# A four-block kernel: fp32 values in attention 0, expert weights prepared and loaded earlier, FFN weights quantised in the expert stage

**Profiler page.** How to read it: one execution, slowest core, us unless ns; L and a number is a source line. 1 busy time by engine, 2 the same in 40 slices (tenths; PEclk the granted TensorE clock), 3 DMA queues, 4 the chain that set the end, 5 groups by cost and what they waited for, 6 DMA issues and landing times. The chain is left out here.

```text
span 1196.6 us, 30461 instructions
## 1 busy us (share of the span) xinstructions
PE 1045.4 (87%) x9431; PEld 876.7 (73%) x9437; DVE 801.0 (67%) x1923; ACT 573.8 (48%) x1328; POOL 447.1 (37%) x554
## 2 busy tenths in 40 slices
PE   5778888589999899999999999996498998995957
PEld 4556666478888788888888888885387888982324
DVE  3699999487676545544454554444689898855958
ACT  1756667257676433333333333331244654545974
POOL 1467777306656200000000000002865687613757
PEclk9899999799999999999999999999599999997979
DMA  4245554538888442222112222203442426100004
GB/s 159 81 143 170 170 169 130 160 104 254 237 250 242 140 90 53 53 53 52 41 46 53 53 53 53 53 26 108 118 132 69 79 81 145 56 1 1 1 1 141
DMA packets 141374, 120.21 MB, mean 100 GB/s; under 512 B 73184, under 2 KB 129760, under 8 KB 141168
## 3 DMA queue, kind: packets, MB, share of 16 engines
q1 hardware_dynamic: 133104, 95.53, 29.2%
q0 software_dynamic: 7472, 22.20, 5.9%
q10 hardware_dynamic: 720, 1.47, 0.3%
HBM read 56.90 MB, written 46.73 MB: 87 GB/s over the span
## 5 line engine op out<-in xcount | busy, mean ns | idle before, releaser
L1860 ACT ACTIVATE e_h<-e_psH,e_b 128x256 f32<-128x256 f32 x440 | 182.9, 471 | 322.8 <-PE e_psH L1817 225.6
L1817 PE MATMUL e_psH<-eT,W_all 128*128 128x256 f16 x2640 | 301.8, 275 | 15.1 <-PEq L527 6.1
L1833 PE MATMUL e_psY<-W_all,e_h 128*128 (+1 forms) x2640 | 297.0, 273 | 0.0
L1817 PEld LDWEIGHTS e_psH<-eT,W_all 128*128 (+1 forms) x2640 | 260.0, 99 | 48.2 <-issue 12.6
L1833 PEld LDWEIGHTS e_psY<-W_all,e_h 128*128 128x128 f16 x2640 | 258.3, 98 | 29.9
L1392 POOL MEMSET a_top<- 128x256 f32 x1 | 0.3, 312 | 425.6 <-POOLq L1617 425.6
L1968 DVE TENSOR_TENSOR e_h<-e_h 128x512 f16<-128x512 f32 x220 | 152.8, 694 | 7.6
L1966 DVE CAST e_h<-e_h 128x512 f16<-128x512 f32 x220 | 95.1, 432 | 75.7 <-ACT e_h L1860 72.6
L1977 DVE SCALAR_TENSOR_TENSOR e_y_out<-e_psY,e_b 128x256 f32<-128x256 f32 x110 | 41.5, 418 | 132.2 <-PE e_psY L1833 130.6
L1423 POOL DMA_INDIRECT a_y_exp<-y_dram,pos x64 | 62.7, 980 | 62.5 <-DVE xall L1535 52.2
L1794 POOL DMA_INDIRECT xs_dram<-e_rows,e_idx x64 | 74.1, 1157 | 26.4 <-issue 17.1
(11 more groups left out here) (225 smaller groups left out, 1786.5 us busy)
## 6 DMA issues: line engine op xcount, KB each, us to landing
stage<-in_w SPq DMA_DIRECT2D x36, 512.0 KB, 4.2
y_dram<-e_y_out SPq DMA_DIRECT2D x55, 256.0 KB, 2.2
xs_dram<-zero SPq DMA_DIRECT2D x32, 312.0 KB
a_x_in<-in_x SPq DMA_DIRECT2D x32, 128.0 KB, 2.0
a_x_res<-in_x SPq DMA_DIRECT2D x32, 128.0 KB, 2.2
x_dram<-a_x_out SPq DMA_DIRECT2D x32, 128.0 KB, 3.1
xs_dram<-a_xs SPq DMA_DIRECT2D x32, 128.0 KB, 1.7
e_rows<-xs_dram POOLq DMA_DIRECT2D x8, 512.0 KB, 5.2
```

The lines of the kernel that those rows point to most:

```text
L1817: last = nc.tensor.matmul(psH[u][:, k * SLOT:(k + 1) * SLOT], flatW[:, bass.ds(e * 4096 + ((m * 2 + wh) * 1024 + f * P), P)], xT[:, four, ...
L1833: last = nc.tensor.matmul(psY[par][:, r * D:(r + 1) * D], h16[:, par, hh, f * SLOT + r * P:f * SLOT + (r + 1) * P], flatW[:, bass.ds(e * 4 ...
L1860: nc.scalar.activation(h32[:, u % 2, k * SLOT:(k + 1) * SLOT], psH[u][:, k * SLOT:(k + 1) * SLOT], ACT.Relu, bias=b1[:, bass.ds(e * FC + 2 ...
```

**Old kernel.**

| What | Value |
|---|---|
| Measured time, median of 3 | 1206.51 us (1203.2 to 1209.85) |
| Profiled execution, its own time | 1198.22 us |
| Span in the profile | 1196.6 us |
| TensorE busy (matmul) | 1045.4 us, 87% |
| VectorE busy | 801.0 us, 67% |
| ScalarE busy | 573.8 us, 48% |
| GpSimd busy | 447.1 us, 37% |
| DMA | 120.21 MB, mean 100 GB/s |

**Task.**

```python
x = x + xattn0(layernorm(x), ctx)      # 8 heads, 64 keys, swishmax:
    # xe = logits * exp(logits - max);  attn = xe / (sum |xe| + 1);  out = attn @ values
x = x + moe(layernorm(x))              # a shared expert and the 2 best of 8, 256 -> 1024 -> 256
x = x + xattn1(layernorm(x), ctx)      # 16 heads of 16, softmax
x = x + ffn(layernorm(x))              # 256 -> 704 -> 256, silu(gate) * up
    # w_gate, w_up, w_down: scale = max |w| along a row / 127; w = clip(round(w / scale)) * scale
```

**Modification.**

- **Attention 0, values.** The transposed probabilities are copied once, in fp32, and the table U is kept in fp32; four fp32 matmuls replace twelve fp16 ones a tile, and VectorE's low half of the probabilities is gone.
- **The shared expert's first four pieces** are loaded and split in the preparation of attention 0 (ScalarE first, GpSimd in between), no longer in its first four tiles.
- **Sixteen other pieces** are loaded in fp32 during steps 6 to 21 of attention 0, into their own places in `W_all`; the expert stage splits them from there. The turned loads of the experts' first four tiles are issued in the last steps of attention 0, which is now written out step by step for all 32 tiles.
- **Experts.** The 16 shared tiles and the first 12 routed ones are written out. The scatter uses four buffers of two tiles, loads two groups ahead and takes its indices without a copy.
- **FFN weights** are loaded, scaled, rounded, widened and stored during the routed tiles, in places that are no longer used; attention 1 only turns them, from step 9.

```diff
+AHEAD_PIECES = tuple(range(REST[1], EARLY)) + tuple(range(14, FIRST_PIECES[2]))
...
+                for k, piece in enumerate(FIRST_PIECES):
+                    sp.dma_start(raw[k], d["w"][piece * P:(piece + 1) * P, :]).then_inc(pieces_loaded, 16)
...
+                act.wait_ge(pieces_loaded, 64)
+                for k in range(4):
+                    nc.scalar.activation(raw[k], raw[k], ACT.Copy, scale=XS).then_inc(pieces_high, 1)
+                for k, piece in enumerate(FIRST_PIECES):
+                    act.wait_ge(pieces_high, 4)
+                    nc.scalar.activation(W_all[:, piece, 0, :], raw[k], ACT.Copy).then_inc(pieces_high, 1)
...
-                        nc.scalar.activation(U[:, b, 2 * x:2 * x + 2, 0, :], bank[:, :].rearrange("p (k d) -> p k d", d=D),
-                                             ACT.Copy, scale=XS).then_inc(hi_done, 1)
+                        nc.scalar.activation(U[:, b, 2 * x, :], bank[:, 0:D], ACT.Copy).then_inc(hi_done, 1)
...
+                if L == 0 and b >= 1:
+                    for k in {1: (0, 1), 2: (2,), 3: (3,)}[b]:
+                        pool.wait_ge(pieces_high, 5 + k)
+                        nc.gpsimd.tensor_tensor(W_all[:, FIRST_PIECES[k], 1, :], raw[k], W_all[:, FIRST_PIECES[k], 0, :],
+                                                ALU.subtract).then_inc(pieces_low, 1)
...
-                        nc.vector.scalar_tensor_tensor(out=U[:, b, 2 * x:2 * x + 2, 1, :],
-                                                       in0=bank[:, :].rearrange("p (k d) -> p k d", d=D), scalar=XS,
-                                                       in1=U[:, b, 2 * x:2 * x + 2, 0, :],
-                                                       op0=ALU.mult, op1=ALU.subtract).then_inc(lo_done, 1)
+                        nc.vector.tensor_copy(U[:, b, 2 * x + 1, :], bank[:, D:2 * D]).then_inc(lo_done, 1)
...
-        FIRST = 12
+        FIRST = NT if first else 12
...
-                skewed(sp, NT, FIRST, [(0, load), (5, load_res), (0, load_piece), (0, clear), (7, store_x), (8, store_n)])
+
+                def load_turned(i, par):
+                    if isinstance(i, int) and NT - AHEAD <= i:
+                        k = i - (NT - AHEAD)
+                        if k == 0:
+                            for h in range(2):
+                                sp.wait_ge(st_s[h], AHEAD * 16)
+                        sp.dma_start_transpose(env["eT"][:, k, :].rearrange("p (c t) -> p c t", t=SLOT),
+                                               d["xs"][k * SLOT:(k + 1) * SLOT, :]).then_inc(env["ld_eT"][k], 16)
+                flat = W_all[:, :, :, :].rearrange("p n h c -> p (n h c)").bitcast(F32)
+
+                def load_ahead(t, _):
+                    if 6 <= t < 6 + len(AHEAD_PIECES):
+                        n = AHEAD_PIECES[t - 6]
+                        sp.dma_start(flat[:, n * 1024:(n + 1) * 1024], d["w"][n * P:(n + 1) * P, :]
+                                     ).then_inc(env["pieces_ahead"], 16)
+                skewed(sp, NT, FIRST, [(0, load), (5, load_res), (0, clear), (7, store_x), (0, load_ahead), (8, store_n),
+                                       (4, load_turned)])
...
-                for k in range(AHEAD):
-                    sp.dma_start_transpose(env["eT"][:, k, :].rearrange("p (c t) -> p c t", t=SLOT),
-                                           d["xs"][k * SLOT:(k + 1) * SLOT, :]).then_inc(env["ld_eT"][k], 16)
...
-                    for ph, uh in ((0, 0), (0, 1), (1, 0)):
-                        off = ((b * NU + u) * 2 + uh) * D
-                        last = nc.tensor.matmul(psO[par % ob][:, 0:D], pT[:, par, ph, u * P:(u + 1) * P], U[:, bass.ds(off, D)],
-                                                start=u == 0 and ph == 0 and uh == 0, stop=u == NU - 1 and ph == 1)
+                    last = nc.tensor.matmul(psO[par % ob][:, 0:D], pT[:, par, u * P:(u + 1) * P],
+                                            U[:, bass.ds((b * NU + u) * D, D)], start=u == 0, stop=u == NU - 1)
...
-                nc.scalar.activation(pT[:, par, 0, :], psP[:, :], ACT.Copy, scale=PS).then_inc(p_hi, 1)
+                nc.scalar.activation(pT[:, par, :], psP[:, :], ACT.Copy).then_inc(p_hi, 1)
...
-            def p_low(i, par):
-                dve.wait_ge(p_hi, i + 1)
-                nc.vector.scalar_tensor_tensor(out=pT[:, par, 1, :], in0=psP[:, :], scalar=PS, in1=pT[:, par, 0, :],
-                                               op0=ALU.mult, op1=ALU.subtract).then_inc(p_lo, 1)
 
...
-            run([(0, load)], {1: [load_params], 2: [load_late], 8: [load_weights], 19: [turn_row], 27: [store_weights],
-                              29: [turn_weights]})
-            sp.wait_ge(ps_["row_ready"], 48)
+            run([(0, load)], {1: [load_params], 2: [load_late], 8: [turn_row], 9: [turn_weights]})
+            sp.wait_ge(ps_["row_ready"], 16)
...
-                {1: [masks_first], 12: [weight_maxima(0)], 14: [weight_maxima(1), sigmoid], 15: [weight_maxima(2)],
-                 16: [weight_scales], 17: [weight_inverses], 10: [mask_high(1)], 18: [mask_high(2)], 26: [mask_high(3)]})
+                {1: [masks_first], 14: [sigmoid], 10: [mask_high(1)], 18: [mask_high(2)], 26: [mask_high(3)]})
...
-        FIRST = 8
+        FIRST = SHARED
...
+            def load_ffn():
+                sp.wait_ge(y_ready, SHARED)
+                for g in range(2):
+                    sp.dma_start(gu[g]["raw"][:, 0:IC - 1, :], d["wgu"][g][0:(IC - 1) * P, :].rearrange("(c p) h -> p c h", p=P)
+                                 ).then_inc(f_loaded, 16)
+                    sp.dma_start(gu[g]["raw"][0:TAIL, IC - 1, :], d["wgu"][g][(IC - 1) * P:INTER, :]).then_inc(f_loaded, 16)
+                sp.dma_start(down_raw, d["wd"].rearrange("(m p) i -> p m i", p=P)).then_inc(f_loaded, 16)
+                sp.dma_start(clip[:, :], d["clip"]).then_inc(f_loaded, 16)
...
+            def store_ffn():
+                sp.wait_ge(f_wide, 7)
+                for g in range(2):
+                    sp.dma_start(d["wi"][g][0:(IC - 1) * P, :].rearrange("(c p) h -> p c h", p=P),
+                                 gu[g]["wide"][:, 0:IC - 1, :]).then_inc(f_stored, 16)
+                    sp.dma_start(d["wi"][g][(IC - 1) * P:INTER, :], gu[g]["wide"][0:TAIL, IC - 1, :]).then_inc(f_stored, 16)
+                sp.dma_start(d["wdi"].rearrange("(m p) i -> p m i", p=P), down_wide).then_inc(f_stored, 16)
+                for m in range(DC):
+                    sp.dma_start(d["dsc"][0:1, m * P:(m + 1) * P].rearrange("o p -> p o"), dsc[:, m:m + 1]
+                                 ).then_inc(f_stored, 16)
...
+            def load_rows(g):
+                k = g % NB
+                if g >= NB:
+                    pool.wait_ge(scattered[k], 2 * SG * 16 * (g // NB))
+                pool.dma_start(rows[:, SG * k:SG * (k + 1), :],
+                               d["xs"][g * SG * P:(g + 1) * SG * P, :].rearrange("(k p) c -> p k c", p=P)
+                               ).then_inc(ld_row[k], 16)
+
+            def scatter(g):
+                k = g % NB
+                wait_apart(pool, env["passed"], ld_row[k], 16 * (g // NB + 1))
+                for n in range(2 * SG):
                     nc.gpsimd.indirect_dma_start(
-                        out=d["xs"][:, :], out_offset=bass.IndirectOffsetOnAxis(ap=idx[:, par, k:k + 1], axis=0),
-                        in_=rows[:, SG * par + k // 2, :], in_offset=None).then_inc(scattered[par], 16)
-            skewed(pool, NT // SG, 4, [(0, load_rows), (1, scatter)])
+                        out=d["xs"][:, :], out_offset=bass.IndirectOffsetOnAxis(ap=flat[:, g * 2 * SG + n:g * 2 * SG + n + 1], axis=0),
+                        in_=rows[:, SG * k + n // 2, :], in_offset=None).then_inc(scattered[k], 16)
+            groups = NT // SG
+            for g in range(groups + 2):
+                if g < groups:
+                    load_rows(g)
+                if g >= 2:
+                    scatter(g - 2)
...
+                    n = REST[k] + t
+                    if n in AHEAD_PIECES:
+                        act.wait_ge(env["pieces_ahead"], 16 * len(AHEAD_PIECES))
+                        if t >= 1:
+                            act.wait_ge(w_lo[k], t)
+                        raw = flatW[:, n * 2048:(n + 1) * 2048].bitcast(F32)
+                    else:
+                        act.wait_ge(ld_w[k], 16 * sum(REST[k] + j not in AHEAD_PIECES for j in range(t + 1)))
+                        raw = stage[:, k, :]
+                    nc.scalar.activation(stage[:, k, :], raw, ACT.Copy, scale=XS).then_inc(w_hi[k], 1)
...
+            def round_gate_up(g):
+                def body():
+                    act.wait_ge(f_scaled, 3)
+                    for c in range(IC):
+                        hgt = height(c)
+                        nc.scalar.activation(gu[g]["int8"][0:hgt, c, :], gu[g]["raw"][0:hgt, c, :], ACT.Copy,
```

(130 more changed lines are left out.)

134 lines of the change are left out of this document (25 added, 109 removed).

**After the run.** Change in run time: -2.3%.

The kernel after takes 1177.27 us, the median of 4 runs (1175.94 to 1178.18). The kernel before, in the same rounds, took 1204.86 us (4 runs, 1198.43 to 1209.85). The ratio is 0.977, 95% interval 0.9743 to 0.9798, so 27.6 us less.

A forecast was written before the change was run, and what follows sets the result against it. The prediction took VectorE to bound attention 0, with TensorE next. Its terms, 8 + 5 + 5 - 2 + 4 = 20 us off 1206.5, with a little more from the clock, gave 1185 us, range 1165 to 1202.

The forecast's parts named there:

- VectorE sets the pace of attention 0, and fp32 values relieve it: Attention 0: VectorE is busy 4.77 of 4.95 us a tile; dropping the low half of the probabilities takes 0.68 us off it.
- The forecast price of TensorE with fp32 values: Attention 0: TensorE comes next, its busy time rising from 4.07 to about 4.5 us; 4.55 us a tile, 0.4 less.
- A 512 KB load in a tile makes it 4.8 us: Attention 0: in sixteen of 32 tiles a weight load adds about 2 us to 2.8 of DMA time; gain 0.1 at most.
- a forecast of 8: Attention 0 as a whole: 16 tiles gain 0.4 us each and 16 gain 0.1 each, 8 us.
- Turned loads in the drain: 5 us: End of attention 0: turned loads of the experts' first tiles, issued after the last store, move into the drain; 5 us gained.
- Fewer pieces and an earlier scatter: 5 us: Fewer pieces beside bias loads and first expert tiles, less ScalarE and GpSimd work in first attention tiles, earlier scatter: 5 us.
- Preparing four pieces delays the tables by 2 us: Preparation of attention 0: preparing four weight pieces there delays the tables, a loss of 2 us.
- FFN weights: 4 us in attention 1, slack in the expert stage: Attention 1 loses the FFN maxima and casts, 4 us gained; in the expert stage every engine but TensorE has slack.

**Why the time came out as forecast, and which steps did not.**

The measured gain is 27.6 us of 1204.9; the forecast sum was 20. The time, forecast at 1185 us, came out at 1177.3; the mechanism behind it was right only in part, and some errors cancelled.

**The main cause.** About half of the gain comes from two parts that belong together: attention 0 is written out, and half of the expert weights are loaded during it. Both together on the kernel before, with the loop of the shared tiles written out too, give 14.3 us. Writing out attention 0 alone gives 6.4 us there; its looped tiles fall from 4.97 to 4.59 us, and part of that is lost again where the routed tiles wait for the last split weights (9.23 us). With the sixteen pieces of 512 KB put back into the expert stage, the kernel after takes 1187.55 us instead of 1177.27, 10.3 us more: the DMA engines are then full beside the shared tiles (share 1.02), and the first routed tile waits 8.48 us for the last split piece instead of 1.98. Third are the turned loads of the first expert tiles: put back behind the last store they cost 7.7 us.

**"VectorE sets the pace of attention 0, and fp32 values relieve it": the first half fits the trace, the second is wrong.** In the loop of before VectorE was busy 28.86 us of 30 and, over 80 us, shows no wait for another engine. But with the fp32 values alone, the loop kept, it was busy 25.77 us, the pace stayed at 4.98 us a tile and the time at 1203.7 us against 1204.28. TensorE had risen from 24.61 to 27.59 us of 30, and VectorE now waited for ScalarE in every tile, so the load had moved and the pace had not. In after, the fp16 pairs put back cost 1.8 us by the medians, no more than the runs differ among themselves. What the forecast overlooked is the loop. The 0.4 us a tile that it gave to the values came from writing the loop out, and the trace of before had shown it: its first tiles, written out already and with the same fp16 values, followed each other every 4.55 us; the steps of 4.63 and 5.31 us in turn began where the loop began. The forecast price of TensorE with fp32 values, 4.55 us a tile, was right for the written-out form: 4.52.

The Trainium skill, in "Runtime: NRT & Kernel Launch", section Instruction fetch mechanics, names the taken branch as a reason to prefer full unrolling. Here a turn of the loop, two tiles, cost 9.9 - 2 x 4.55 = 0.8 us. On VectorE 0.3 us of it is idleness that no engine explains, and some of its instructions take longer in the loop (the negated maximum 276 ns in the mean instead of 200). What part is the branch, the fetch or the address arithmetic in registers, no run here separates.

**"A 512 KB load in a tile makes it 4.8 us": wrong.** The forecast added the transfer times of a tile's loads as if they ran one after another and set the pace. With a DMA share of 0.94 and 0.88 most tiles beside the sixteen loads took 4.52 us, as those without. The input tiles landed later (median 3.6 us after issue instead of 2.0), mostly in time; one kept VectorE waiting 1.28 us, and its tile took 5.34 us. Other runs with these loads show such waits of 0.2 to 2.5 us, or none.

Between the first and the last output attention 0 became 7.6 us shorter, against a forecast of 8. That is luck: the forecast gave 0.4 us to sixteen of 32 tiles for the fp32 values; what happened is that the 20 looped tiles lost the loop, each 4.97 us before and 4.52 after but for the one late input.

**"Turned loads in the drain: 5 us": right.** The stretch before the first expert matmul fell by 4.8 us. Put back, these loads cost 7.7 us. TensorE's longer stop is 5.2 us of it (6.49 instead of 1.31); where the rest comes from is open. In the profiled run the second expert tile also took 7.07 us instead of 5.40, but it did so too in a run whose first stop was 1.08 us.

**"Fewer pieces and an earlier scatter: 5 us": too small, and half the wrong cause.** Taken out of the kernel after, the pieces alone are worth 10.3 us; on the kernel before they add 7.9 us to the writing out (14.3 - 6.4). The scatter's new order is worth nothing measurable: with the old order the kernel took 1176.28 us. In the profiled run of before the stop at this place was 3.50 us, shorter than the 7.35 us in the trace with fp32 values in the loop, so one trace of before undersold the term. In the two profiled runs the expert stage did not become shorter at all (594.2 and 595.8 us), and the FFN weights, prepared in it now, are one reason.

**"Preparing four pieces delays the tables by 2 us": wrong.** ScalarE had made their high halves by 23.2 us and then still waited until 25.4 us for TensorE's first product; the first output of attention 0 came at 69.6 us instead of 72.0. What gave these 2.4 us was not separated. Runs that keep the preparation of before have it at 70.3 to 73.4 us, runs with the new one at 69.2 to 70.9.

**"FFN weights: 4 us in attention 1, slack in the expert stage": wrong in both sizes.** Attention 1 got 7.5 us shorter between its first and last output. The expert stage did not have the slack: VectorE waited 11.33 us for the loads in its fixed order, TensorE stopped for 3.19 us and then took 1.5 us more for its next 24 matmuls. With the weights prepared in attention 1 again, the expert stage was 6.4 us shorter and the kernel took 1179.49 us, so the net worth is 2.2 us.

The single prices add up: 6.4 (writing out) + 10.3 (pieces) + 7.7 (turned loads) + 2.2 (FFN) + 1.8 (values) - 1.0 (scatter) = 27.4 us. The first was measured on the kernel before, the others on the kernel after, and they need not add, so the agreement with 27.6 is partly luck; the last three are each no larger than the spread of the runs. The kernel after with the loop of attention 0 put back, with its first twelve routed tiles in the loop, and with the maxima one step later, which should take away VectorE's wait, was not tried.

**What to carry to other kernels.**

Before the relief of an engine that is busy 96% is given a price, look for a stretch of the same trace in which the same work goes faster, and ask which engine comes next: here the written-out tiles ahead of the loop had the answer. Move bulk loads out of a stretch whose DMA share is near one into one whose buffers are deep enough, and judge them by what ends last at the next change of stage, not by the stage's pace. A wait for a load must be put into an engine's fixed order only where the load has landed: an engine with half its time idle can still stop TensorE.

**What the runs showed that was not expected.**

- In attention 0 a DMA share of 0.94 at 300 GB/s cost the tiles little, one wait of 1.28 us for an input tile, while with all 32 pieces in the shared tiles a share of 1.02 at 275 GB/s came with 6.7 us instead of 4.0 for the landing of a piece and with TensorE at 28.15 of 30 us.
- A stop can be paid twice, in idleness and in a lower clock behind it, but was not each time. After 9.23 us of idleness the granted clock was 0.83 over the stretch of 30 us. After the stop of 2.99 us in the fourth expert tile of after, 24 matmuls took 4.46 us; after a stop of 2.99 us at the same place in the run with the FFN weights back in attention 1 they took 2.79, as at full clock.
- The times of before lay over 16 us (1194.6 to 1210.5, more than 30 runs), the four of after over 2.2 us. The stop at the first routed tile was 3.5 us in the trace of before and 7.35 and 9.23 us in two that keep its loads in place; that this stop makes the spread is likely, and was not shown.
